# Attention-and-feed-forward tiles woven into the gather turns of a graph layer: 45 of 49 in two halves, three turns a tile, in place of 23 in one piece, six turns a tile

## The chip, the cores and the metric

One core of one Trainium2 chip. The metric is the device time of one execution in microseconds (us): the kernel before took 3227.05 us (median of 3 runs, 3222.12 to 3228.98). The engines that matter are TensorE (PE in the profile; PEld are its weight loads), VectorE (DVE), ScalarE (ACT), GpSimd (POOL), and the queue of SyncE (SP), which issues plain transfers. Each engine works through its own list of instructions in order, and waits on semaphores for the others.

## The reference

One layer of a graph network on 6250 nodes of 512 numbers with 100,000 edges, sorted by destination. Cut to what matters here:

```python
xn = _layernorm(x, axis=-1)
# graph part: for each node the sum of its neighbours' rows, then two products
agg = jax.ops.segment_sum(xn[col], row, num_segments=xn.shape[0])
gnn = relu(xn @ self_w.T + self_b + agg @ neigh_w.T + neigh_b)
# mix part: an attention without softmax over pairs, then a feed-forward block
sa = _flow_attention(_layernorm(xn, g1, be1), ...)      # ends in  o @ Wo + bo
y = xn + sa
h = _layernorm(y, g2, be2)
mix = y + (gelu(h @ W1 + b1) @ W2 + b2)
x = x + gnn + mix
# routed part: 8 experts, the best 2 of each row, weighted
x = x + moe(_layernorm(x))
```

The kernel multiplies by `neigh_w` before it gathers, so that the sum over the neighbours is a sum over rows of `y_d`, one row for each edge.

## The kernel before

The 6250 nodes are 49 tiles of 128 rows. The stages follow each other, with a barrier of all engines between two: the edge list is sorted and split into 834 edge tiles of 128 edges, each of which belongs to one node tile; then come the products for the graph part and the attention's sums over all nodes; then the two stages that the change touches; then the router and the experts. Products are made in three terms of a high and a low part (`split_products`, L180: high by high, high by low, low by high).

**The front stage** (from L1307) takes the first `FRONT` = 26 of the 49 node tiles through the rest of the mix part. For one tile of 128 rows these are: scale the queries (`scaled_q`), transpose them on TensorE (`turn_q`), copy the high part on ScalarE (`high_q`) and make the low part on VectorE (`low_q`), 12 matmuls with the attention's matrix (`attention`), add the row itself (Y), row statistics, on GpSimd 1/sqrt by a power (`root`), normalise (`normal`), transpose (`turn_u`), high and low part, 12 matmuls of 256 columns (`first_products`), bias and gelu, transpose (`turn_hidden`), high and low part, 6 matmuls (`second_products`), and the sum, which goes to `xm_d` in HBM (`mixed`, `store`). A program (`stages`) lets tiles overlap: one tile is in its products while the next is in its transposes.

**The gather stage** (from L1526) makes the sum over the neighbours, and on the side the last `FUSED` = 23 node tiles. It has 139 turns of 6 edge tiles. In a turn GpSimd issues 6 indirect DMAs (L1623; each brings 128 rows of `y_d`, 256 KB, to `gathered`; the row numbers come from a small tile `from8` that VectorE copies each turn, `indices`, L1736), preceded by a tiny operation on `pace` (L1621). VectorE makes 6 one-hot matrices in one operation (`hot`, L1730: it compares `PC`, the numbers 0 to 127 held in a PSUM bank, with `row_f`, each edge's row in its node tile). TensorE multiplies each one-hot matrix by its gathered rows into one of six PSUM banks `PA` (`spread`, L1654; a fp32 matmul is two passes in the profile). VectorE adds each bank to the node tile's sum in SBUF (`add`, L1743). Buffers for gathered rows and one-hot matrices are double: the gathers of turn t wait until the matmuls of turn t-2 are done. The matmul of bank j waits for the add of bank j in the turn before.

The order is written out by hand. One node tile is spread over six turns, the loop runs over tiles, and one PSUM bank `PM` holds everything that a tile needs in turn: transposed queries, attention, transposed rows, first products, transposed hidden rows, second products. So a tile's steps are strictly one after another, and the next tile begins (`turn_q`) when the last has left the bank (`mixed`). `root` stands on GpSimd ahead of the fourth turn's gathers. The lines of the steps in the profile: L1661 `turn_q`, L1671 `turn_u`, L1681 `turn_hidden`, L1748 `scaled_q`, L1753 `xn_with_bias`, L1757 the low parts, L1777 Y, L1781 and L1784 statistics, L1790 `sum_up`, L1795 `normal`, L1801 bias, L1806 `mixed`, L1631 and L1633 `root`.

Of the kernel before, what the change touches and what calls it, by code (L numbers as in the profile page):

```python
# [82 lines left out]
def gps_layer_kernel(nc, x, src, dst, self_wT, self_b, neigh_wT, neigh_b, Wq, bq, Wk, bk, Wv, bv, Wo, bo,  # L83
# [119 lines left out]
    with top:  # L203

        G = Scope()
        FUSED = 23
        FRONT = TILES - FUSED
        STEPS = 6
        assert FUSED * STEPS < ETILES // GRP
# [4 lines left out]
        eps_c, mhalf = consts[:, 0:1], consts[:, 1:2]  # L214
# [19 lines left out]
        row_f = Held.sb("row_f", [P, ETILES])  # L234
# [151 lines left out]
        def merge_levels(e, levels, n):  # L386
# [44 lines left out]
            e.tensor_scalar(row_f[:, :], from_t[:, :], float(N), 2.0 * P, ALU.is_ge, ALU.mult).then_inc(s_table, 1)  # L431
            yield
            e.wait_ge(s_table, 5)
            e.tensor_tensor(row_f[:, :], row_f[:, :], rows.bitcast(I32), ALU.add).then_inc(s_table, 1)
# [3 lines left out]
        with nc.Block() as block:  # L438
# [22 lines left out]
            def _(e):  # L461
# [22 lines left out]
                e.memset(mhalf, -0.5).then_inc(s_cons, 1)  # L484
                e.memset(pace[:, :], 0.0).then_inc(s_cons, 1)
# [5 lines left out]
                e.wait_ge(s_cons, 17)  # L491
# [68 lines left out]
            def _(e):  # L560
# [30 lines left out]
                e.wait_ge(s_cons, 17)  # L591
# [715 lines left out]
        with nc.Block() as block:  # L1307
# [138 lines left out]
            def _(e):  # L1446
# [69 lines left out]
                def mixed(t, s):  # L1516
# [12 lines left out]
        from8 = Ds.two("from8", [P, GRP], I32)  # L1529
# [3 lines left out]
        AL = Ds.sb("AL", [P, C, P], F32R)  # L1533
        HH = Ds.sb("HHf", [P, HC, P], F32R)
# [6 lines left out]
        columns = block_mask  # L1541
        QS, HB = keys[0][:, 0:D], keys[0][:, D:D + HID]
        X, XN = keys[1][:, 0:D], keys[1][:, D:2 * D]
        XM = Ds.sb("XMf", [P, D])[:, :]
        PA = [Ds.ps(f"PA{j}", [P, D]) for j in range(GRP)]
        PC = Ds.ps("PC", [P, P])
        PM = Ds.ps("PM", [P, D])
        PMT = PM[:, :].rearrange("p (c n) -> p c n", n=P)
        s_cols = sem("s_cols")
        s_rowf = sem("s_rowf")  # L1550
        f_from = flow("f_from")
        f_pace = flow("f_pace")
# [11 lines left out]
        flows = [f_from, f_pace, *g_in, f_hot, f_emm, f_add, x_in, xn_in, qs_in, xm_out, f_qs, f_tq, f_qh, f_ql, f_po,  # L1564
                 f_xnb, f_y, f_st, f_mv, f_rs, f_u, f_tu, f_uh, f_ul, f_ph, f_hb, f_hg, f_th, f_hh, f_hl, f_pf, f_sum,
                 f_xm]

        def woven(e, tile):


            with e.Fori(0, FUSED - 1, 1) as m:
                tile(m)
            tile(FUSED - 1)

        with nc.Block() as block:

            @block.sync
            def _(e):
# [8 lines left out]
                def load_x(m, rows=P):  # L1587
                    e.dma_start(X[0:rows, :], tile_rows(x, m + FRONT, rows)).then_inc(x_in.sems[0], 16)

                def store(m):  # L1590
                    e.wait_ge(f_xm.sem, f_xm.after(m))
                    e.dma_start(tile_rows(xm_d, m + FRONT), XM).then_inc(xm_out.sems[0], 16)

                def tile(m, rows=P):
# [920 lines left out]
```

## Time and profile before

| | |
|---|---|
| median of 3 runs | 3227.05 us |
| the profiled execution, its time | 3223.98 us |
| its span, first to last instruction | 3222.1 us |
| busy in the span: PE, DVE, POOL, ACT | 84%, 71%, 43%, 21% |
| mean granted TensorE clock (1 is full speed) | 0.935 |

The span is one execution, taken by the hardware profiler; 1.9 us lie around it. Times in rows are us from the span's start. A row of the timeline gives the start, the duration, the engine, the line, the operation with its output and inputs, how many instructions are merged in the row, and in brackets how long the engine was idle before and what ended that. Operations of one engine overlap a little (a VectorE operation of 0.69 us can be followed 0.61 us after its start), so that what an operation costs in a full list is the distance from start to start.

The front stage's work stands from about 1147 to 1370 us, the gather stage from 1372 to 2477 us, the router and experts behind it.

### The profile page before, as it was taken

What the parts mean: (1) busy time and instruction counts of PE and PEld (TensorE: products, weight loads), DVE (VectorE), ACT (ScalarE), POOL (GpSimd) and SP (SyncE); (2) the same over time, 40 slices, a digit from 0 to 9 for tenths busy, and PEclk for the clock granted to TensorE, in tenths of its full rate; (3) what the DMA queues carried; (4) which work ended last, traced back from release to release, by engine and by line L of the source; (5) the groups of instructions that cost most, each with busy time, mean ns of one, the idle gap of its engine ahead of it and who ended that gap; (6) DMA issues with size and microseconds to landing.
All of it is one profiled execution on the core that took longest, in us unless ns stands there. A gap on an engine that the chain in (4) does not pass through costs nothing. (4 is left out here: it accounts for less than half of the span.)

```text
span 3222.1 us, 47703 instructions
## 1 busy us (share of the span) xinstructions
PE 2716.3 (84%) x11182; PEld 1777.0 (55%) x11183; DVE 2281.6 (71%) x3682; ACT 684.4 (21%) x1216; POOL 1373.7 (43%) x1895
## 2 busy tenths in 40 slices
PE   0499999799788779878889888988986885898998
PEld 0288888455577557633334333333332873777786
DVE  4599977666566358767777777777775668566666
ACT  7044444011111123300000000000000442333332
POOL 1300000000000011177777777777775974555565
PEclk9899999899898989999999999999998557999999
DMA  6144443446466353377777777777777762675564
GB/s 222 41 155 154 147 150 143 179 179 244 168 243 228 135 207 130 111 215 224 220 225 223 220 226 227 223 219 228 225 215 168 255 218 72 233 255 196 188 195 141
DMA packets 257956, 615.96 MB, mean 191 GB/s; under 512 B 32566, under 2 KB 37183, under 8 KB 257880
## 3 DMA queue, kind: packets, MB, share of 16 engines
q0 software_dynamic: 95392, 315.82, 32.4%
q1 hardware_dynamic: 131998, 242.54, 21.7%
q10 hardware_dynamic: 30490, 56.65, 4.8%
q8 instruction: 39, 0.64, 0.1%
q14 instruction: 37, 0.30, 0.0%
HBM read 460.79 MB, written 159.74 MB: 193 GB/s over the span
## 5 line engine op out<-in xcount | busy, mean ns | idle before, releaser
L1654 PE MATMUL PA<-gathered,onehot 128*128 128x512 f32 x1668 | 831.3, 618 | 89.3 <-DMA gathered<-y_d,from 73.2
L1623 POOL DMA_INDIRECT gathered<-y_d,from x834 | 804.8, 965 | 234.5 <-issue 204.6
L1743 DVE TENSOR_TENSOR agg<-agg,PA 128x512 f32 x834 | 571.7, 686 | 263.9 <-PE PA L1654 216.1
L1654 PEld LDWEIGHTS PA<-gathered,onehot 128*128 128x128 f32 x1668 | 279.2, 190 | 551.3 <-DVE agg L1743 310.5
L1350 POOL TENSOR_TENSOR sc_e<-mv_e,consts 128x1 f32<-128x1 f32 x26 | 11.6, 444 | 728.0 <-DVE mv_e L1498 728.0
L938 POOL MEMSET e_acc<- 128x56 f32 x1 | 0.1, 144 | 461.9 <-POOLq L145 461.9
L2455 DVE TENSOR_TENSOR ZLm<-PTZm,ZHm 128x512 fp32r<-128x512 f32 x112 | 77.4, 691 | 151.4 <-ACT ZHm L2433 151.4
L2388 PE MATMUL PHm<-e_hi,ZHm 128*128 x448 | 137.7, 307 | 5.3 <-DVE ZLm L2455 3.8
L1730 DVE TENSOR_TENSOR onehot<-PC,row_f 128x768 f32<-128x768 f32 x139 | 132.2, 951 | 1.4
L2388 PE MATMUL PHm<-e_hi,ZLm 128*128 x448 | 126.4, 282 | 0.0
L2388 PE MATMUL PHm<-e_lo,ZHm 128*128 x448 | 126.2, 282 | 0.0
L2352 POOL DMA_INDIRECT ZX<-zx_d,from_m x112 | 110.0, 983 | 28.4 <-issue 19.6
L1101 DVE TENSOR_TENSOR SOc<-PW,bias_self 128x512 f32<-128x512 f32 x49 | 33.7, 688 | 106.2 <-PE PW L180 106.2
L336 DVE TENSOR_TENSOR keys<-keys 128x512 f32<-128x512 f32 x153 | 108.7, 711 | 0.0
L1116 DVE TENSOR_REDUCE dots<-QA 128x56 f32<-128x3584 f32 x28 | 108.5, 3876 | 0.1
L2406 PE MATMUL PYm<-e_hi,HHm 128*128 x224 | 99.8, 445 | 9.6 <-DVE HLm L2475 4.2
L335 DVE TENSOR_TENSOR keys<-keys 128x512 f32<-128x512 f32 x153 | 105.8, 692 | 0.0
L1713 ACT ACTIVATE AH<-PM 128x512 fp32r<-128x512 f32 x23 | 13.7, 597 | 428.6 <-PE PM L1671 428.6
L2427 ACT ACTIVATE HBm<-HBm,w_m 128x256 f32<-128x256 f32 x112 | 57.1, 510 | 221.6 <-DVE HBm L2449 221.6
L2388 PEld LDWEIGHTS PHm<-e_hi,ZHm 128*128 128x128 f32 x448 | 85.0, 190 | 22.5 <-issue 17.1
L2397 PE MATMUL PTZm<-ident,ZX 128*128 128x128 f32 x448 | 70.2, 281 | 31.5 <-DMA ZX<-zx_d,from_m 31.5
L2461 DVE SCALAR_TENSOR_TENSOR ZX<-e2b_rows,slot_w,ZX 128x512 f32<-128x512 f32 x112 | 84.3, 753 | 14.4 <-issue 7.6
(440 smaller groups left out, 6502.9 us busy)
## 6 DMA issues: line engine op xcount, KB each, us to landing
Qc<-q_d SPq DMA_DIRECT2D x14, 1792.0 KB, 16.3
Kc<-k_d SPq DMA_DIRECT2D x14, 1792.0 KB, 16.2
gathered<-y_d,from POOLq DMA_INDIRECT x834, 3.7
xn_d<-XN SPq DMA_DIRECT2D x49, 256.0 KB, 3.0
q_d<-Q SPq DMA_DIRECT2D x49, 256.0 KB, 2.0
k_d<-K SPq DMA_DIRECT2D x49, 256.0 KB, 2.0
v_d<-V SPq DMA_DIRECT2D x49, 256.0 KB, 2.0
keys<-xn_d ACTq DMA_DIRECT2D x49, 256.0 KB, 5.8
```

The source lines that it names most:

```text
L335: e.tensor_tensor(low, below, above, ALU.min).then_inc(s_sort, 1)
L336: e.tensor_tensor(high, below, above, ALU.max).then_inc(s_sort, 1)
L1116: e.tensor_reduce(dots[s][:, :, i * H:(i + 1) * H], heads(QA), AX.X, ALU.add)\
L1623: e.indirect_dma_start(gathered[s][j][:, :], None, y_d, bass.IndirectOffsetOnAxis(from8[s][:, j:j + 1], 0))\
L1654: e.matmul(PA[j][:, :], onehot[s][:, j, :], gathered[s][j][:, :], start=True, stop=True)\
L1730: e.tensor_tensor(onehot[s][:, :, :], PC[:, :].unsqueeze(1).broadcast_to([P, GRP, P]), row_f[:, bass.ds(GRP * t, GRP)].unsqueeze(2).broadc ...
L1743: e.tensor_tensor(rows, rows, PA[j][:, :], ALU.add).then_inc(f_add.sem, 1)
L2352: e.indirect_dma_start(ZX[s][:, :], None, table, bass.IndirectOffsetOnAxis(from_m[:, s:s + 1], 0))\
L2388: mm = e.matmul(PH[s % 2][:, 0:HID], a[:, s % 2, c, :], b[:, bass.ds(n, 1), c, :].rearrange("p e n -> p (e n)"), start=(c == 0 and i == 0) ...
L2406: mm = e.matmul(PY[s % 2][:, :], a[:, s % 2, m, :], b[:, bass.ds(n, 1), m, :].rearrange("p e n -> p (e n)"), start=(m == 0 and i == 0), st ...
L2455: e.tensor_tensor(ZL[:, s % 2, :, :], PTZ[s % 2][:, :, :], ZH[:, s % 2, :, :].bitcast(F32), ALU.subtract).then_inc(f_zl.sem, 1)
L2461: e.scalar_tensor_tensor(out=ZX[s][:, D:2 * D], in0=e2b_rows[:, bass.ds(n, 1), :].rearrange("p e n -> p (e n)"), scalar=slot_w[:, bass.ds( ...
```

## The change

`FUSED` goes from 23 to 45 and `FRONT` from 26 to 4. A woven node tile takes three turns in place of six, in two halves: in one period of three turns the engines do the first half of tile m (queries, attention, statistics, in the bank `PM` with `AH`, `AL`) and the second half of tile m-1 (feed-forward, in a new bank `PF` with new `UH`, `UL`). 46 periods are 138 of the 139 turns. The PSUM bank `PC` is given up for `PF`: the column numbers are now read from SBUF (`minus_columns`, negated, as `minus_row` is). `indices` and `pace` go from the turns; the gathers read their row numbers from `from_t` directly, each waits for its own matmul of two turns ago, and GpSimd's list is written out turn by turn without a loop. The other engines loop over two periods. XM lies in the memory of `both`, a table that later stages fill.

```diff
-        FUSED = 23
+        FUSED = 45
         FRONT = TILES - FUSED
-        STEPS = 6
+        STEPS = 3
...
+        UH = Ds.sb("UHf", [P, C, P], F32R)
+        UL = Ds.sb("ULf", [P, C, P], F32R)
...
-        PC = Ds.ps("PC", [P, P])
         PM = Ds.ps("PM", [P, D])
+        PF = Ds.ps("PFf", [P, D])
...
+        def periods(e, period):
+            period(0, 0)
+            period(1, 1)
+            with e.Fori(2, FUSED - 3, 2) as m:
+                period(m, 0)
+                period(m + 1, 1)
+            for m in range(FUSED - 3, FUSED + 1):
+                period(m, m % 2)
...
                 def gather(t, s):
-                    e.wait_ge(f_emm.sem, f_emm.freed(t))
-                    e.wait_ge(f_from.sem, f_from.after(t))
-                    e.wait_ge(f_pace.sem, f_pace.after(t - 1))
-                    e.tensor_tensor(pace[:, 1:2], zeros[:, 0:1], zeros[:, 1:2], ALU.add).then_inc(f_pace.sem, 1)
                     for j in range(GRP):
+                        e.wait_ge(f_emm.sem, f_emm.after(t - 2, j + 1))
                         e.indirect_dma_start(gathered[s][j][:, :], None, y_d,
-                                             bass.IndirectOffsetOnAxis(from8[s][:, j:j + 1], 0))\
+                                             bass.IndirectOffsetOnAxis(from_t[:, GRP * t + j:GRP * t + j + 1], 0))\
...
+                for t in range(turns):
+                    if t % STEPS == 0 and 0 < t <= STEPS * FUSED:
+                        root(t // STEPS - 1)
                     gather(t, t % 2)
...
                 def turn_q(m):
                     e.wait_ge(f_qs.sem, f_qs.after(m))
-                    e.wait_ge(f_xm.sem, f_xm.after(m - 1))
+                    e.wait_ge(f_y.sem, f_y.after(m - 1))
...
                 def turn_u(m):
                     e.wait_ge(f_u.sem, f_u.after(m))
+                    e.wait_ge(f_xm.sem, f_xm.after(m - 1))
...
+                def period(m, s):
+                    t = m * STEPS
+                    behind = {}
+                    if attends(m):
+                        behind[2] = lambda: turn_q(m)
+                    if feeds(m):
+                        behind[4] = lambda: turn_u(m - 1)
+                    spread(t, s, behind)
+                    behind = {}
+                    if attends(m):
+                        behind[0] = lambda: attention(m)
+                    if feeds(m):
+                        behind[3] = lambda: first_products(m - 1)
+                    spread(t + 1, 1 - s, behind)
+                    behind = {}
+                    if feeds(m):
+                        behind[1] = lambda: turn_hidden(m - 1)
+                        behind[5] = lambda: second_products(m - 1)
+                    spread(t + 2, s, behind)
...
+                def period(m, s):
+                    t = m * STEPS
+                    hot(t + 1, 1 - s)
+                    add(t, 0)
+                    add(t, 1)
+                    if not known(m) or m >= 2:
+                        mixed(m - 2)
+                    add(t, 2)
+                    add(t, 3)
+                    if attends(m):
+                        low_q(m)
+                    add(t, 4)
+                    add(t, 5)
+                    if attends(m):
+                        xn_with_bias(m)
+
+                    hot(t + 2, s)
+                    add(t + 1, 0)
+                    add(t + 1, 1)
+                    if feeds(m):
+                        low_u(m - 1)
+                        sum_up(m - 1)
+                    add(t + 1, 2)
+                    add(t + 1, 3)
+                    if attends(m):
+                        y_of(m)
+                    add(t + 1, 4)
+                    if feeds(m):
+                        bias(m - 1)
+                    add(t + 1, 5)
+                    if attends(m):
+                        y_statistics(m)
+
+                    hot(t + 3, 1 - s)
+                    add(t + 2, 0)
+                    add(t + 2, 1)
+                    if not known(m) or m + 1 < FUSED:
+                        scaled_q(m + 1)
+                    add(t + 2, 2)
+                    add(t + 2, 3)
+                    if feeds(m):
+                        low_hidden(m - 1)
+                    add(t + 2, 4)
+                    add(t + 2, 5)
+                    if attends(m):
+                        normal(m)
...
-                    e.tensor_tensor(onehot[s][:, :, :], PC[:, :].unsqueeze(1).broadcast_to([P, GRP, P]),
-                                    row_f[:, bass.ds(GRP * t, GRP)].unsqueeze(2).broadcast_to([P, GRP, P]),
+                    e.tensor_tensor(onehot[s][:, :, :], minus_columns[:, :].unsqueeze(1).broadcast_to([P, GRP, P]),
+                                    minus_row[:, bass.ds(GRP * t, GRP)].unsqueeze(2).broadcast_to([P, GRP, P]),
                                     ALU.is_equal).then_inc(f_hot.sem, 1)
```

The first `period` is TensorE's (`behind[j]` runs right after the matmul of bank j), the second VectorE's. The three turns of a period are called A, B and C below.

GpSimd, inside a tile. Before, `root` stands between the third and the fourth turn of a tile, and `pace` before each turn's gathers:

```order
L1631 TENSOR_TENSOR sc_f<-mv_f,consts 128x1
L1632 ISA
L1633 TENSOR_TENSOR rs_f<-sc_f,consts 128x1
L1618 ISA
L1619 REGISTER_ALU
L1621 TENSOR_TENSOR pace<-zeros 128x1
L1623 DMA gathered_0<-y_d,from 128x512
L1623 DMA gathered_1<-y_d,from 128x512
```

The same place now:

```order
L1636 DMA gathered_4<-y_d,from_t 128x512
L1636 DMA gathered_5<-y_d,from_t 128x512
L1644 TENSOR_TENSOR sc_f<-mv_f,consts 128x1
L1646 TENSOR_TENSOR rs_f<-sc_f,consts 128x1
L1636 DMA gathered_0<-y_d,from_t 128x512
L1636 DMA gathered_1<-y_d,from_t 128x512
```

`pace` and the register instructions are gone, and `root` comes every 18 gathers in place of every 36: after the turn in which the tile's statistics are made there is one more turn of gathers, then `root`, then the next period's.

TensorE, the first turn of a tile and the attention. Before, the attention (`PM<-wmix`) followed the six matmuls of the turn in which the queries were transposed:

```order
L1661 MATMUL PM<-ident,keys 128x128 x4
L1653 REGISTER_ALU
L1654 MATMUL PA<-gathered_3,onehot 128x512
L1653 REGISTER_ALU
L1654 MATMUL PA<-gathered_4,onehot 128x512
L1653 REGISTER_ALU
L1654 MATMUL PA<-gathered_5,onehot 128x512
L180 MATMUL PM<-wmix_hi,AH 128x512
```

Now the transposes of the tile before (`PFf<-ident,ksum`, `turn_u`) and the first matmul of the next turn stand ahead of it:

```order
L1660 MATMUL PA<-gathered_3,onehot 128x512
L1659 REGISTER_ALU
L1660 MATMUL PA<-gathered_4,onehot 128x512
L1678 REGISTER_ALU
L1680 MATMUL PFf<-ident,ksum 128x128 x4
L1659 REGISTER_ALU
L1660 MATMUL PA<-gathered_5,onehot 128x512
L1656 REGISTER_ALU
L1659 ISA
L1660 MATMUL PA<-gathered_0,onehot 128x512
L180 MATMUL PM<-wmix_hi,AH 128x512
```

So the attention of tile m needs the seventh gather behind `root` of tile m-1.

## Rows read from the trace of the kernel before

**Rows 1.** Busy us by stretch: PE, PEld, DVE, ACT, POOL, clock, DMA, GB/s.

```profile
1382.60:2438.60 1056.00, 945.77 (x2520) 403.20 (x2518) 808.15 (x1374) 45.06 (x90) 824.43 (x989) 1.00 0.74 222
2500.00:2600.00 100.00, 85.70 (x393) 82.61 (x394) 66.98 (x195) 44.81 (x98) 90.52 (x165) 0.50 0.76 255
```

**Rows 2.** Lines L1493 and L1519: count, min/median/max ns, first and last start.

```profile
L1493 DVE TENSOR_TENSOR Ye<-PO,keys x26: 690/692/693, 1155.3 to 1351.4; 128x512 f32<-128x512 f32 x26
...
L1519 DVE TENSOR_TENSOR XMe<-PF,XMe x26: 671/678/692, 1180.6 to 1368.8; 128x512 f32<-128x512 f32 x26
```

**Rows 3.** Timeline of GpSimd in one tile: start, duration, operation, idle before.

```profile
1812.36 0.94 POOL L1623 DMA_INDIRECT gathered<-y_d,from  x1 [0.30 <-issue]
1813.67 0.96 POOL L1623 DMA_INDIRECT gathered<-y_d,from  x1 [0.15 <-issue]
...
1819.93 0.95 POOL L1623 DMA_INDIRECT gathered<-y_d,from  x1 [0.30 <-issue]
1820.89 0.21 POOL L1631 TENSOR_TENSOR sc_f<-mv_f,consts 128x1 f32<-128x1 f32 x1
1821.17 0.57 POOL L1633 TENSOR_TENSOR rs_f<-sc_f,consts 128x1 f32<-128x1 f32 x1
...
1822.08 1.00 POOL L1623 DMA_INDIRECT gathered<-y_d,from  x1 [0.17 <-issue]
1823.39 1.42 POOL L1623 DMA_INDIRECT gathered<-y_d,from  x1 [0.30 <-issue]
1825.12 1.02 POOL L1623 DMA_INDIRECT gathered<-y_d,from  x1 [0.30 <-PE PA L1654]
```

**Rows 4.** Timeline of VectorE in the same tile.

```profile
1813.88 0.69 DVE L1743 TENSOR_TENSOR agg<-agg,PA 128x512 f32 x1 [1.47 <-PE PA L1654]
...
1817.66 0.69 DVE L1781 BATCH_NORM_STATS2 stats_f<-qsum 128x6 f32<-128x512 f32 x1
1818.39 0.18 DVE L1784 BATCH_NORM_AGGREGATE mv_f<-stats_f 128x2 f32<-128x6 f32 x1
...
1820.94 0.95 DVE L1730 TENSOR_TENSOR onehot<-PC,row_f 128x768 f32<-128x768 f32 x1
1821.80 0.68 DVE L1743 TENSOR_TENSOR agg<-agg,PA 128x512 f32 x1
1822.71 0.69 DVE L1743 TENSOR_TENSOR agg<-agg,PA 128x512 f32 x1 [0.23 <-DVE agg L1743]
1823.32 0.68 DVE L1790 TENSOR_TENSOR XMf<-keys,qsum 128x512 f32<-128x512 f32 x1
1823.94 0.69 DVE L1743 TENSOR_TENSOR agg<-agg,PA 128x512 f32 x1
```

**Rows 5.** Timeline of TensorE and its weight loads in the same tile.

```profile
1806.79 0.42 PEld L1661 LDWEIGHTS PM<-ident,keys 128*128 128x128 f32 x4 [1.56 <-DVE XMf L1806]
...
1809.79 0.50 PE L180 MATMUL PM<-wmix_hi,AH 128*128 128x512 f32 x1
...
1812.71 6.17 PE L1654 MATMUL PA<-gathered,onehot 128*128 128x512 f32 x14
...
1813.14 0.19 PEld L1654 LDWEIGHTS PA<-gathered,onehot 128*128 128x128 f32 x1 [0.24 <-issue]
...
1813.56 0.19 PEld L1654 LDWEIGHTS PA<-gathered,onehot 128*128 128x128 f32 x1 [0.24 <-issue]
```

**Rows 6.** The gathers, L1623: durations in ns, and us from issue to landing.

```profile
L1623 POOL DMA_INDIRECT gathered<-y_d,from x834: 942/949/1462, 1374.4 to 2464.5; - x167
...
DMA to landing us min/median/max: 3.3/3.7/10.6
```

**Rows 7.** Adds, L1743, whole stage; and, timeline, the first of turn 135.

```profile
L1743 DVE TENSOR_TENSOR agg<-agg,PA x834: 670/686/690, 1382.6 to 2476.3; 128x512 f32 x167
...
2438.59 0.68 DVE L1743 TENSOR_TENSOR agg<-agg,PA 128x512 f32 x1
```

**Rows 8.** The page's group of L1623: busy us, mean ns, idle before.

```profile
L1623 POOL DMA_INDIRECT gathered<-y_d,from x834 | 804.8, 965 | 234.5 <-issue 204.6
```

More of the change, by code:

```diff
@@ L1811, in turn @@
+                e.wait_ge(s_cols, 1)
+                hot(0, 0)
+                scaled_q(0)
+                periods(e, period)
+                for t in range((FUSED + 1) * STEPS, turns):
+                    if t + 1 < turns:
+                        hot(t + 1, (t + 1) % 2)
                     for j in range(GRP):
                         add(t, j)
-                        if j == 1 and after_two:
-                            after_two()
-                        if j == 3 and after_four:
-                            after_four()
@@ L1817, in turn @@
-                    if ahead and not (isinstance(t, int) and t + 2 >= turns):
-                        indices(t + 2, s)
-                def first_half(m):
-                    turn(m * STEPS + 1, 1, lambda: y_of(m), lambda: y_statistics(m))
-                    turn(m * STEPS + 2, 0, lambda: sum_up(m), lambda: normal(m))
-                    turn(m * STEPS + 3, 1, lambda: low_u(m))
-                def tile(m):
-                    first_half(m)
-                    turn(m * STEPS + 4, 0, lambda: bias(m), lambda: scaled_q(m + 1))
-                    turn(m * STEPS + 5, 1, lambda: low_hidden(m), lambda: xn_with_bias(m + 1))
-                    turn(m * STEPS + 6, 0, lambda: mixed(m), lambda: low_q(m + 1))
@@ L1831, in _ @@
-                indices(0, 0)
-                indices(1, 1)
-                hot(0, 0)
-                scaled_q(0)
-                xn_with_bias(0)
-                turn(0, 0, None, lambda: low_q(0))
-                with e.Fori(0, FUSED - 1, 1) as m:
-                    tile(m)
-                last = FUSED - 1
-                first_half(last)
-                turn(last * STEPS + 4, 0, lambda: bias(last))
-                turn(last * STEPS + 5, 1, lambda: low_hidden(last))
-                turn(last * STEPS + 6, 0, lambda: mixed(last), ahead=last * STEPS + 7 < turns)
@@ L1844, in _ @@
-                for t in range(last * STEPS + 7, turns):
-                    turn(t, t % 2, ahead=t + 1 < turns)
+                        if t == (FUSED + 1) * STEPS and j == 1:
+                            mixed(FUSED - 1)
         Ds.close()
```

169 lines of the change are left out of this document (78 added, 91 removed).

## The prediction

> **What bounds the kernel now.** I read the busy time by stretch first. In the gather stage, from the first add of turn 0 to the first add of turn 135, three engines are near their limit: TensorE 946 of 1056 us, GpSimd 824, VectorE 808, at a granted clock of 1.00 [rows 1]. Busy shares don't say which one binds; the timeline of GpSimd does. A gather takes 0.95 us there and 0.30 us pass before the next, so one costs 1.25 us; six with the `pace` between two turns (1.31 us from gather to gather in place of 1.25) are 7.56 us, and `root` with what follows it comes once per tile: from the gather before it to the one behind it 2.15 us [rows 3]. Then the second gather behind `root` lasts 1.42 us and the first and third some 1.0, against a median of 0.949 [rows 3, 6]. So a tile of six turns costs GpSimd 6 x 7.56 + 0.84 + 0.6 = 46.8 us. The stretch of 135 turns, 22.5 tiles, took 1056.1 us [rows 7], 46.9 a tile. GpSimd issues gathers without a stop: it is the bound, and the woven tiles are free. The front stage is a pipeline: 26 tiles, one each 7.84 us by the starts of Y, 7.53 by those of the final sum [rows 2].
>
> **What the change removes.** 22 tiles leave the front stage: 22 x 7.84 = 172 us by Y, 166 by the final sum, which catches up while the pipeline drains. I take 170. Filling and draining are paid by the remaining four as by the 26.
>
> **What it adds: three turns, call them a period, must now hold a whole tile on every engine.** The kernel before needs 3 x 7.82 = 23.47 us for three turns [rows 7]. What each engine needs now:
>
> GpSimd: 18 gathers at 1.25 = 22.5. `root` is 0.85 us from sc's start to rs's end and some 0.15 to the next gather, in place of 0.30: +0.72 with the 0.02 ahead of it. The slower gathers behind it: +0.05 and +0.07 surely, +0.47 if the second one's delay stays: 23.4 to 23.8 us [rows 3]. `pace` and `indices` are worth only 0.06 us a turn on GpSimd, the copy on VectorE was hidden.
>
> VectorE, from start to start [rows 4]: a one-hot operation 0.86, an add followed by an add 0.91, an add followed by something else 0.61, something else of 512 columns 0.62. So an operation put between two adds costs only 0.3 net, since it covers the add's own waiting. A period has 3 one-hots (2.6), 8 adds before an add (7.3), 10 others (6.1), seven operations of 512 columns (4.3), two of 256 (0.9, estimated), statistics (0.73 and some 0.25) and the normalisation (0.55, estimated): 22.7 us.
>
> TensorE: the passes of a fp32 matmul follow 0.43 apart, so 36 passes are 15.4; attention 2.9 from its first matmul to the next gather's, which counts one pass of waiting; first products half as many columns, second products half as many matmuls, some 1.45 each; ten transposes at 0.1 [rows 5]: 22.2 us.
>
> All three stand within 1.5 us of the 23.47 that a period takes today, so no engine alone makes it longer by much. What can is a loop through several. I followed one from the end of the attention of tile m, all in us after it, with TensorE's first pass at 0:
> - the add of turn B's bank 1 starts 1.17 later (1812.71 to 1813.88) [rows 4, 5]. VectorE then does that add, `low_u`, `sum_up`, two adds, Y, add, bias, add at the distances above: 0.61 + 0.62 + 0.62 + 0.91 + 0.61 + 0.62 + 0.61 + 0.45 + 0.61, so the statistics start at 6.8 and end 0.91 later, at 7.7;
> - GpSimd's `root` waits for them: 0.85, and 0.15 to the next gather: 8.7;
> - six gathers of turn A go ahead of the one that the attention waits for: 1.31 + 1.73 + 1.32 as in rows 3 and three at 1.25 = 8.1: the seventh starts at 16.8;
> - it lands 3.7 later [rows 6]: 20.5. Its two passes 0.86, then the attention 2.9: 24.3.
>
> The other way round this loop, through turn C (VectorE makes `low_hidden` some 12.8 after 0, TensorE's second products wait for it from about 11.2, then turn A's six matmuls, two sets of transposes, one matmul of B and the attention), I get 23.9. So the loop over `root` decides, at 24.3.
>
> **The one-hot operation's operand** is the unknown. `PC` was in PSUM; now both inputs are in SBUF. In the trace such an operation holds a gather: `sum_up` reads SBUF twice, starts at 1823.32, and the gather issued at 1823.39 takes 1.42 us in place of 0.95, to about the end of what it overlaps [rows 3, 4]; the one-hot with `PC` at 1820.94 delays nothing of that size. Bounds for the price of a one-hot: zero, if it always falls between two gathers' starts, and 0.8 us, if it always covers one. In the loop above one of the three one-hots (turn B's, behind turn A's adds) and `scaled_q` lie between `root` and the seventh gather; the 0.47 in the sum stands for one hit. I add half a hit more, 0.4: **24.7 us a period**, between 24.3 and 25.1. The Trainium skill, page "SBUF — State Buffer", section "SBUF: two separate sides", has a rule for this that speaks against the change: a VectorE instruction with two SBUF inputs contends with a GpSimd instruction that reads SBUF, and whichever starts first keeps the shared port for the whole instruction. By that rule the gather at 1823.39, which has to read its row numbers from SBUF, waits, and that is what the row shows; the page adds that `tensor_tensor` was not seen to stall a DMA issued from GpSimd, and there the row differs.
>
> **The sum,** against the profiled execution's 3224. The front stage: -170. The gather stage: until the first add 8 us pass as before (1374.4 to 1382.6), and the last four turns, in which the gathers land late (up to 10.6 us after issue) and not GpSimd's issue sets the pace, keep their 38 us (2438.6 to 2476.3 and one add) [rows 6, 7]. The 45 periods between: 45 x 24.7 = 1112 in place of 1056: +55. The extra transfers of a tile, four of 256 KB a period beside 18 gathers of 256 KB, are 22 in 24.7 us, 234 GB/s; the stretch moves 222 today, and 2500 to 2600 us has 255 [rows 1]: hidden. 3224 - 170 + 55 = 3109; the median of the runs shown lies 3 above that execution: **3112 us**. Its own range, for 24.2 to 25.5 a period and 166 to 172 off the front: 3085 to 3150.
>
> **The rivals.**
> 1. GpSimd alone stays the bound: the buffers of two turns let it run ahead of `root`, and a period is 23.4. Then 45 x 23.4 = 1053, -3: 3224 - 170 - 3 + 3 = 3054. For it: `root` never waited for the statistics in the tile shown (the aggregate ends at 1818.57, `root` starts at 1820.89 right behind a gather) [rows 3, 4]. Against it: that had three turns' work behind a bank that stands still half of the tile, and now only one turn lies between.
> 2. The port: each of the three one-hots covers a gather's start for 0.8 us, and each of the three operations that read SBUF twice (`scaled_q`, `xn_with_bias`, `sum_up`) for 0.5: 23.4 + 2.4 + 1.5 = 27.3 us a period. 45 x 27.3 = 1229, +172: 3229, no gain at all; half of these hits give 25.3 and 3140. For it: the 1.42. Against it: 1.25 us from start to start of the gathers leaves room, and the median of 0.949 over 834 gathers says that most of today's operations of that kind miss [rows 6].
> 3. The other side: TensorE's granted clock falls to the lower of its levels (1.2 of 2.4 GHz) in the gather stage. For it: from 2500 to 2600 us the clock is 0.50 although TensorE is busy 86% of the time, and the new order has TensorE wait in each period ahead of the second products. Against it: 1.00 through the whole stretch today at 90% busy [rows 1]. At the lower level the 22 us of passes are 44, 19 more than a period has. The gain that is left, 115 us, is gone when 6 of the 45 periods run so; from there the kernel is slower than before. If a third of them do, 15 x 19 = 285: 3112 + 285 = 3397.
>
> That fewer tiles are woven than said is no case: the order shows a `root` each 18 gathers.
>
> **How the numbers follow.** Forecast 0.56. Rival 1 0.20 (3040 to 3085). Rival 2 0.16, spread from 3150 to 3229. Rival 3 0.08. Less than 0.2% either way, 6 us, can't be told from no change by a measurement of this kernel. Only the end of rival 2 falls there, 0.02; rival 3 is slower: 0.08. Faster: 0.90. The range leaves out the tail of rival 1 below 3045, the end of rival 2 above 3185, and rival 3: 3045 to 3185.
>
> **What would show it.** In the profile after: the front stage's Y four times and not 26, the gather stage about 170 us earlier. In the stage GpSimd idle ahead of `root`, waiting for the statistics, about 0.9 us in each period (24.7 less 23.8): that is the loop. If it never waits there and gathers stand 1.25 apart throughout, rival 1 holds. If the gathers' mean duration goes from 0.965 [rows 8] to 1.1 or more, the port is dearer than I took it. A period of 24.7 reads as 8.2 us a turn; TensorE should wait ahead of the second products for `low_hidden`, 1 to 2 us. The forecast is wrong if the period lies outside 24.2 to 25.5, or if another stage's length changes.

## The result

The changed kernel takes 3272.49 us (median of 4 runs, 3267.97 to 3276.29), the kernel before, run beside it, 3226.98: a ratio of 1.0141, 95% interval 1.0128 to 1.0154. It is 45 us slower; 3112 was forecast, so 160 us are missing.

The front stage did what was forecast. Its Y stands there four times, and the first add of the gather stage comes at 1206.4 us in place of 1382.6 [rows 2, 7], 176 us earlier. Behind the gather stage nothing changed (745 us from the last add's end to the end of the span before, 744 after). All that was lost lies between the first and the last add: 1316.7 us in place of 1093.7 [rows 7], 223 more where 55 were expected.

```profile
L1494 DVE TENSOR_TENSOR Ye<-PO,keys x4: 692/692/692, 1156.1 to 1176.8; 128x512 f32<-128x512 f32 x4
...
L1765 DVE TENSOR_TENSOR agg<-agg,PA x834: 673/687/691, 1206.4 to 2523.1; 128x512 f32 x167
```

By stretch (columns as in rows 1) none of the three busy engines is nearer its limit than before. TensorE's busy share fell to 86% of 1000 us, and the granted clock, 1.00 in this stage before, is 0.93:

```profile
1400.00:2400.00 1000.00, 858.12 (x2650) 456.41 (x2648) 723.21 (x1182) 69.85 (x140) 674.52 (x696) 0.93 0.67 202
```

The groups of the page (busy us and mean ns, then idle us before and what ended it) show who waits. GpSimd sits idle 161.8 us ahead of `root`, 3.6 a tile; a gather's mean went from 0.965 [rows 8] to 0.996, and `root`'s first operation takes 0.94 us where it took 0.21 [rows 3]. VectorE sits idle 111.8 us ahead of the one-hot operation, where nothing waited before:

```profile
L1636 POOL DMA_INDIRECT gathered<-y_d,from_t x834 | 830.4, 996 | 249.1 <-issue 195.3
...
L1756 DVE TENSOR_TENSOR onehot<-block_mask,minus_row 128x768 f32<-128x768 f32 x139 | 132.8, 955 | 111.8 <-PE PA L1660 59.9
...
L1644 POOL TENSOR_TENSOR sc_f<-mv_f,consts 128x1 f32<-128x1 f32 x45 | 42.4, 942 | 161.8 <-DVE mv_f L1807 161.8
```

The distances between the 45 `root`s are 28.5 us in the mean, not 24.7, and in the loop they alternate: about 26.3, then about 31. The engines' loops hold two periods, so the long one is the one with the backward branch. VectorE's timeline there:

```profile
1827.55 0.54 DVE L1818 TENSOR_SCALAR ksum<-qsum,mv_f,rs_f 128x512 f32<-128x512 f32 x1
1833.80 0.96 DVE L1756 TENSOR_TENSOR onehot<-block_mask,minus_row 128x768 f32<-128x768 f32 x1 [5.71 <-issue]
```

`normal` is the last operation of the loop's body, the one-hot operation its first. 4.7 to 7.2 us pass between them behind each of the 19 backward branches. The trace names an add's matmul as the releaser in 11 of the 19, and nothing ("issue") in the others. TensorE is what suffers next: it waits for the sum of the second products (`mixed`), which stands behind the one-hot operation in VectorE's list, and its granted clock is 0.68 and 0.63 in the ten us from 1833 on, in which that wait ends, and 1.00 around them:

```profile
1837.16 1.11 PE L1680 MATMUL PFf<-ident,ksum 128*128 128x128 f32 x4 [4.45 <-DVE both L1829]
```

```profile
1828.00:1833.00 5.00, 4.71 (x14) 1.71 (x12) 0.09 (x1) 0.60 (x1) 3.78 (x5) 1.00 0.76 202
1833.00:1838.00 5.00, 0.84 (x4) 0.84 (x5) 3.60 (x6) 0.00 (x0) 4.09 (x4) 0.68 0.85 261
1838.00:1843.00 5.00, 5.00 (x13) 2.67 (x12) 4.37 (x7) 0.60 (x1) 3.78 (x5) 0.63 0.80 256
1843.00:1848.00 5.00, 5.00 (x22) 3.17 (x21) 2.76 (x5) 0.00 (x0) 2.44 (x3) 1.00 0.65 200
```

One more row differs: the queue that brings instructions. From 1400 to 2330 us it moved 85 packets of some 8 KB (queue: packets, MB, share), 2 before. In the idle time shown, one packet came between 1828 and 1829 us and one between 1831 and 1832.

```profile
q14 instruction: 85, 0.70, 0.2%
```

### The profile page after: what moved, and what is told of

Read it like the earlier page. It is cut to its first block and busy times, and to the rows that moved or that the text cites. A ratio compares the mean times of both kernels' runs of the same rounds, so it can differ in the third digit from the quotient of the medians.

```text
span 3267.6 us, 46359 instructions
## 1 busy us (share of the span) xinstructions
PE 2711.2 (83%) x11182; PEld 1830.8 (56%) x11183; DVE 2263.7 (69%) x3542; ACT 660.8 (20%) x1195; POOL 1393.9 (43%) x1757
## 5 line engine op out<-in xcount | busy, mean ns | idle before, releaser
L1636 POOL DMA_INDIRECT gathered<-y_d,from_t x834 | 830.4, 996 | 249.1 <-issue 195.3
L1660 PEld LDWEIGHTS PA<-gathered,onehot 128*128 128x128 f32 x1668 | 313.0, 201 | 391.7 <-issue 276.3
L1351 POOL TENSOR_TENSOR sc_e<-mv_e,consts 128x1 f32<-128x1 f32 x4 | 1.5, 367 | 583.2 <-DVE mv_e L1499 583.2
L1756 DVE TENSOR_TENSOR onehot<-block_mask,minus_row 128x768 f32<-128x768 f32 x139 | 132.8, 955 | 111.8 <-PE PA L1660 59.9
L1726 ACT ACTIVATE AH<-PM 128x512 fp32r<-128x512 f32 x45 | 26.9, 597 | 480.6 <-PE PM L1669 480.6
L1735 ACT ACTIVATE keys<-keys 128x256 f32<-128x256 f32 x45 | 18.7, 417 | 506.7 <-DVE keys L1824 506.7
L1644 POOL TENSOR_TENSOR sc_f<-mv_f,consts 128x1 f32<-128x1 f32 x45 | 42.4, 942 | 161.8 <-DVE mv_f L1807 161.8
L1680 PE MATMUL PFf<-ident,ksum 128*128 128x128 f32 x180 | 36.0, 335 | 78.3 <-DVE both L1829 78.3
```

The source lines that it names most:

```text
L1636: e.indirect_dma_start(gathered[s][j][:, :], None, y_d, bass.IndirectOffsetOnAxis(from_t[:, GRP * t + j:GRP * t + j + 1], 0))\
L1660: e.matmul(PA[j][:, :], onehot[s][:, j, :], gathered[s][j][:, :], start=True, stop=True)\
L1756: e.tensor_tensor(onehot[s][:, :, :], minus_columns[:, :].unsqueeze(1).broadcast_to([P, GRP, P]), minus_row[:, bass.ds(GRP * t, GRP)].unsq ...
```

## The experiments

**Theory A:** VectorE's loop no longer stays in the engine's instruction memory, so that the code at the target of the backward branch is fetched in each iteration. **Theory B:** the new order makes VectorE wait for TensorE or for registers there. And independently of these: is the period without the branch, 26.3 us and not 24.7, really set by the loop over `root`?

By the compiled lists, VectorE's loop has 332 instructions (316 before), its branch included, and begins at number 1662 (1553 before). The expectations count without the instructions that only wait for a semaphore: 314 and 307, beginning at 1236 and 1137; what that changes stands at e9. Tiny memsets ahead of the loop (each writes one column of a buffer that nobody reads) move it and change nothing else: in e1, e5 and e6 the first `root` starts within 1.2 us of where it was, in the kernel before (e2, e12) 4 to 7 us later. In the runs with memsets the first edit is always this one, with another count:

```diff
+        filler = Ds.sb("filler", [P, 128])
...
+                for i in range(100):
+                    e.memset(filler[:, i:i + 1], 0.0)
                 e.wait_ge(s_cols, 1)
                 hot(0, 0)
```

**The changed kernel, loop moved by 100 (e1).**

> The changed kernel with 100 tiny memsets put on VectorE ahead of the gather stage's loop, nothing else; the loop's instructions on VectorE then begin 100 places later in its list and lie in two blocks of 256 instructions, counted from the list's start, where the changed kernel's lie in three. Theory A: VectorE's idle time of 4.7 to 7.2 us once per loop iteration (19 times, 112 us in all) is the fetching of instructions after the loop's backward branch, and it comes because two blocks are held and the loop needs three. Then the idle time ahead of the one-hot operation goes, the instruction queue's 0.88 MB in the stage fall to about the 0.02 MB of the kernel before, TensorE's granted clock in the stage goes back to 1.00, the periods all take about 26.3 us, and the time is about 3272 - 20 x 4.7 = 3180 us (3160 to 3195). Theory B: VectorE waits there for TensorE (the trace names it in 11 of 19 rows) or for the registers of the loop. Then the shift changes nothing: 3272 us.

Measured: 3184.0 us, ratio 0.987 (0.9854 to 0.9887). So nearly 90 us hung on where the loop lies, and theory B falls: the order of work is the same. But the idle time was not gone, it was 3.1 us in place of 5.8, and the packets were as many (92). The clock is back at 0.99 (1250 to 2350 us).

**The kernel before, loop moved by 110 (e2).**

> The kernel before with 110 tiny memsets on VectorE ahead of the gather stage's loop, so that its loop, which lies in two blocks of 256 instructions, lies in three. Theory A (instructions are fetched anew after the backward branch): VectorE now idles some 5 us in each of its 22 iterations, the instruction queue moves near 1 MB in the stage in place of 0.02, and the kernel gets slower; how much depends on what GpSimd can make up, between 0 and 22 x 5 = 110 us; my value is 60, 3287 us. Theory B (the idle time belongs to the new order of work): 3227 us, no stall, no instruction traffic.

Measured: 3287.0 us, 1.0192 (1.0175 to 1.0209). The old order now idles 3.3 to 4.5 us an iteration and moves 91 packets:

```profile
L1733 DVE TENSOR_TENSOR onehot<-PC,row_f 128x768 f32<-128x768 f32 x139 | 132.4, 952 | 76.9 <-PE PA L1655 76.9
```

That the row names TensorE is the trace's guess: with 110 memsets fewer there is no such wait.

**VectorE's part without a loop (e4):** `periods(e, period)` replaced by `for m in range(FUSED + 1): period(m, m % 2)`, on VectorE alone.

> The changed kernel with VectorE's part of the gather stage written out for all 46 periods, no loop and no backward branch on VectorE; the other engines as they are. Theory A: no branch, no idle time ahead of the one-hot operation, about the shifted kernel's time (3160 to 3195), although the instruction queue now moves about as many bytes as in the changed kernel or more, in order. Rival: fetching itself limits VectorE; then it idles at the block borders too, and the time stays at 3230 to 3272. Theory B (a wait for TensorE): 3272.

Measured: 3206.1 us, 0.9939. No idle time ahead of the one-hot operation. So it is the branch; but the list read in order is 20 us dearer than the loop in a good place, as e15 below shows again.

**Placed like the kernel before (e5, 157 memsets; e6, 29; e12, the kernel before with 128).**

> The changed kernel with 157 tiny memsets on VectorE ahead of the gather stage's loop: the loop's first instruction then has the same place in its block of 256 instructions as in the kernel before. The shift by 100 left 3.1 us of idle time ahead of the one-hot operation in each iteration and as many instruction packets as without it, so that counting blocks alone did not say where the loop must lie. Theory A (place decides whether the loop stays in VectorE's instruction memory): at the place at which the kernel before has no idle time this one has none either, the instruction queue moves under 0.15 MB from 1400 to 2330 us (GpSimd's written-out list), every period is like those of the shifted kernel without a branch, 25.9 us, and the time is 3184 - 20 x 1.2 = 3160 us. Rival: the loop is longer than the one before by 7 instructions and is read anew wherever it lies; then 3.1 to 5.7 us of idle time stay and the time is 3184 to 3272.

> The same with 29 memsets: the loop's first instruction has the same place in a piece of 128 instructions (8 KB, the size of the instruction queue's packets) as in the kernel before, but lies in the other half of a block of 256. If pieces of 128 decide, no idle time and about 3160 us as with 157. If blocks of 256 decide, the idle time stays, 3.1 or 5.7 us an iteration, and the time is 3184 to 3272.

> The kernel before with 128 memsets ahead of its loop, in place of 110: the loop is shifted by one whole piece of 128 instructions. Theory: the place within a piece decides, and the memsets themselves cost nothing that shows: no idle time, no instruction traffic, 3225 us. Rival: the memsets or the shift over a block of 256 cost by themselves, as with 110: 3287.

Measured: 3185.9, 3188.0 and, for the kernel before, 3230.6 us (1.0006, 0.9996 to 1.0016). In all three the idle time is gone, and the instruction queue is nearly silent (e5: 7 packets in the stretch with 85):

```profile
L1757 DVE TENSOR_TENSOR onehot<-block_mask,minus_row 128x768 f32<-128x768 f32 x139 | 132.5, 953 | 1.5
```

157 memsets and 29 differ by 128 instructions, and so do 128 and none. So the place modulo 128 instructions (8 KB in the compiled list, the size of one packet) decides, and the memsets cost nothing that shows. Theory A stands. The size of 3160 fell: without idle time the period is 26.6 us, as in e1 with 3.1 us. The wait of 3 us was covered.

**Is it "three packets' worth"? (e9, 55 memsets, with `root` moved as in e7)**

> The run that took 3080 us (root behind three gathers, 157 memsets), with 55 memsets. Theory: what VectorE keeps is pieces of 128 instructions, and the loop runs without fetching where it touches three of them. All runs so far fit this if the real list begins 15 to 33 instructions earlier than the list that I count: shifts of 29 and 157 touch three pieces, 0 and 100 four. A shift of 55 then touches three as well: no idle time, 3080 us. Rival: it must lie as in the kernel before (29, 157) for another reason: idle time of 3.1 to 5.7 us an iteration, 3130 to 3190.

Measured: 3186.3 us where e7 has 3080.6; idle time 3.8 to 4.8 us an iteration. The expectation missed, but by its count and not by its rule: it had left out the instructions that only wait for a semaphore. By the full count, in pieces of 128 from the list's start, every loop that was fetched anew touches four pieces, and every loop that was not touches three:

| kernel | first instruction's place in its piece | instructions | pieces | fetched |
|---|---|---|---|---|
| before, e12 | 17 | 316 | 3 | no |
| e5, e6, e7, e8 | 27 | 332 | 3 | no |
| e13, e14 | 27 | 334 | 3 | no |
| e9 | 53 | 332 | 4 | yes |
| e1, e3 | 98 | 332 | 4 | yes |
| the changed kernel, e11 | 126 | 332 | 4 | yes |
| e2 | 127 | 316 | 4 | yes |
| e10 | 25 | 392 | 4 | yes |

e9 misses by one instruction: 53 + 332 = 385, and three pieces are 384. The rule is read off these runs; none was made to test it. The Trainium skill, page "Runtime: NRT & Kernel Launch", section "Instruction fetch mechanics", has the mechanism: a taken branch whose target is not among the two blocks of 256 instructions held must wait for a DMA. The stall and its packets agree. Read as "the loop must lie in two blocks of 256", it differs from the runs: counted from the list's start the changed kernel's loop lies in two and is fetched, and no other start of the blocks makes that true for before, e5, e6, e12 and false for the changed kernel, e1 and e2. The runs decide.

**`root` behind three gathers (e3 with 100 memsets, e7 with 157, e11 with none).**

```diff
                     for j in range(GRP):
+                        if j == 3 and t % STEPS == 0 and 0 < t <= STEPS * FUSED:
+                            root(t // STEPS - 1)
                         e.wait_ge(f_emm.sem, f_emm.after(t - 2, j + 1))
...
-                    if t % STEPS == 0 and 0 < t <= STEPS * FUSED:
-                        root(t // STEPS - 1)
```

> The shifted kernel (100 memsets) with root of the tile placed behind the third gather of the period's first turn on GpSimd in place of ahead of the first. Theory: without the idle time the period is still set by the loop over root (attention, statistics, root, seven gathers, attention), 26.3 us in the periods without the idle time, with GpSimd waiting 1.5 us for the statistics. Then root behind three gathers takes its three gathers out of the loop and the period falls to what GpSimd and VectorE need, 23.5 to 24.5 us: 80 to 125 us less than the shifted kernel, 3055 to 3100 if that one is at 3180. Rival: GpSimd or VectorE alone already sets 26 us (dearer root, dearer one-hot rows, gathers held up); then the time is that of the shifted kernel within 10 us.

> 157 memsets, and root placed on GpSimd behind the third gather of the period's first turn, as in the run with 100 memsets that took 3132 us. Theory: without any idle time at the branch and with three gathers out of the loop over root the period is what the engines need, 24.5 us: 3132 - 44 x 0.9 = 3092 us. Rival: at 25.4 the period is already set by one engine (VectorE's list or TensorE's), and the idle time of 3 us was hidden: 3120 to 3132.

> The changed kernel with root behind the third gather and no memsets, so that the loop's idle time of 5.7 us stays. If the two causes add: 3272 less what moving root gave at the good place (3186 - 3080 = 106) is 3166. If idle time that was partly covered by the wait in the loop over root is now paid in full (as the 3.1 us cost nothing with root in front, and 2.6 of 3.1 us with root behind): 3080 + 20 x 5.2 = 3184. If moving root is worth nothing while the idle time is there: 3272.

Measured: 3132.2 (0.9715), **3080.6 (0.955, 0.9534 to 0.9566)** and 3253.2 us (1.007). At the good place, moving `root` by three gathers takes 105 us off e5: the loop over `root` was what set 26.6. e7 beats both kernels. Its period is 24.2 us, `root` waits in none of 45, TensorE's clock is 1.00 at 94% busy:

```profile
1250.00:2300.00 1050.00, 989.01 (x3284) 534.18 (x3284) 895.52 (x1471) 85.77 (x172) 812.83 (x870) 1.00 0.78 237
```

```profile
L1639 POOL DMA_INDIRECT gathered<-y_d,from_t x834 | 833.2, 999 | 249.0 <-issue 171.9 <-PE PA L1661 77.1
...
L1647 POOL TENSOR_TENSOR sc_f<-mv_f,consts 128x1 f32<-128x1 f32 x45 | 10.5, 233 | 1.1
```

18 gathers at 0.999 + 0.30 and `root` at 0.8 are 24.2: now GpSimd's issue is the bound. With the idle time left in place (e11, 5.3 to 7.4 us) the same edit gave 19 us, not 105; the next runs are about that.

**What a wait of VectorE costs (e13, e14):** e7 with one more operation at the start of each iteration, no fetching.

```diff
                     t = m * STEPS
+                    if not known(m) and s == 0:
+                        e.tensor_reduce(filler[:, 160:208], minus_columns[:, :].unsqueeze(1).broadcast_to([P, 48, P]), AX.X, ALU.add)
                     hot(t + 1, 1 - s)
```

> The run that took 3080 us (157 memsets, root behind three gathers) with one more operation on VectorE at the start of each loop iteration, a sum over 48 x 128 numbers of one SBUF tile that nobody uses, some 6.4 us (an estimate: 6144 columns at the pace of the 768 columns of a one-hot operation would be 7.6 us, less what an operation costs by itself). No instruction is fetched. Theory: any wait of VectorE of this length makes TensorE wait ahead of the transposes for the sum of the second products, its granted clock falls to the lower level for some us behind the wait, and an iteration gets longer by more than the wait, as in e11 (5.8 us cost 8.7): 3080 + 20 x 9 = 3260 us. Rival: the fetching itself does the additional harm; then an iteration gets longer by the operation less 0.5 us of slack, 3080 + 20 x 6 = 3200 us.

> The same with a sum over 24 x 128 numbers, some 3.2 us. Theory: TensorE's wait is short, its clock stays at the higher level, and an iteration gets longer by the wait less some slack, as with the 3.0 us of idle time in e3 (2.6): 3080 + 20 x 2.7 = 3134 us. Rival: the price is a fixed multiple of the wait, 1.5: 3176 us.

Measured: 3223.2 and 3132.7 us; the operations took 6.55 and 3.35 us. Twenty of them: 7.1 us an iteration for 6.55, 2.6 for 3.35. The short one costs what 3.1 us of fetching cost 19 times (e3, also 52 us over e7). The long one costs more than its length, but less than my 9. Behind it TensorE's wait is 5.17 us, and its clock falls to the lower level and comes back:

```profile
1930.22 1.12 PE L1681 MATMUL PFf<-ident,ksum 128*128 128x128 f32 x4 [5.17 <-DVE both L1830]
```

```profile
1930.00:1935.00 5.00, 4.78 (x10) 2.62 (x11) 4.40 (x8) 0.60 (x1) 3.21 (x4) 0.50 0.86 232
1935.00:1940.00 5.00, 5.00 (x17) 3.39 (x16) 1.76 (x4) 0.00 (x0) 1.83 (x2) 0.87 0.44 135
1940.00:1945.00 5.00, 5.00 (x22) 2.94 (x21) 4.68 (x9) 0.42 (x1) 1.74 (x2) 1.00 0.48 127
```

In e11 the clock falls twice in an iteration, right behind TensorE's wait of 5.24 us, and again some 20 us later behind a wait of 1.96 us ahead of the second products:

```profile
1894.58 1.11 PE L1680 MATMUL PFf<-ident,ksum 128*128 128x128 f32 x4 [5.24 <-DVE both L1829]
...
1915.12 0.50 PE L180 MATMUL PFf<-w_hi,HHf 128*128 128x512 f32 x1 [1.96 <-DVE HLf L1792]
```

```profile
1895.00:1900.00 5.00, 5.00 (x12) 2.71 (x11) 3.85 (x7) 0.60 (x1) 3.32 (x4) 0.57 0.77 243
1900.00:1905.00 5.00, 5.00 (x20) 3.08 (x19) 2.97 (x6) 0.00 (x0) 1.89 (x3) 1.00 0.32 97
1915.00:1920.00 5.00, 4.88 (x10) 2.72 (x11) 3.45 (x6) 0.00 (x0) 3.78 (x5) 0.66 0.64 190
```

Over 1250 to 2300 us the clock is 0.92 in e11, 0.95 in e13, 0.99 in e14 and 1.00 in e7. So a large part of the price of a wait lies in the wait that TensorE gets from it and in the slow stretch behind that, and comes without any fetching too. Fetching costs more than that in two runs: e11 pays 9.1 us for 6.0 (173 us over e7, by 19) where e13 pays 7.1 for 6.55, and e9 pays 5.6 for 4.3 (106 us by 19). The 0.03 between the clocks of e11 and e13 is 31 us over that stretch, about 1.7 an iteration (an estimate). Why the second fall comes in e11, and whether fetching does harm of its own beyond the clock, stays open.

**The port (e8: the one-hot operation of turn C behind that turn's first two adds; e10: six operations of 128 columns with a scalar for each partition in its place, on e7 with 120 memsets).**

> 157 memsets, root where the change has it, and the one-hot operation of the period's last turn placed on VectorE behind that turn's first two adds; in the changed kernel it starts right behind the statistics, when GpSimd starts root. Theory (port): the one-hot operation reads SBUF twice and holds root's first operation, 0.95 us in place of 0.20; behind the adds it no longer covers it, root's first operation falls to 0.2 us, and as the loop over root sets the period, each is 0.75 us shorter: 34 us less than the run with 157 memsets alone. Rival: root's first operation is long for another reason (its operand, its wait) or the loop doesn't decide; within 8 us of that run.

> The run that took 3080 us, with the one-hot matrices made by six operations of 128 columns with a scalar for each partition in place of one of 768 columns with two inputs; 120 memsets, since the loop is longer by 60 instructions. Theory (port): an operation with one full SBUF input no longer holds GpSimd, the mean of a gather falls from 1.00 to 0.95 us and, as GpSimd's list (18 gathers and root, no waits) is the 24.2 us of a period, the period falls by 0.9 to 23.3: 3040 us. Rivals: the price is VectorE's access to SBUF as such and the gathers stay at 1.00, 3080; or VectorE's list gets too long by six operations of 0.2 us in place of one of 0.86 us three times a period (+1 us, 24.6 us with the other 21 operations) and becomes the bound, 3090 to 3110. If the loop no longer fits, idle time ahead of the first one-hot operation shows it.

Measured: 3189.6 us, against 3185.9 of e5: nothing gained. But `root`'s first operation did fall to 0.18 us in the mean, and the one-hot operation, now from 1838.60 to 1839.55, lengthens a gather instead:

```profile
1836.41 0.19 POOL L1645 TENSOR_TENSOR sc_f<-mv_f,consts 128x1 f32<-128x1 f32 x1 [1.46 <-DVE mv_f L1808]
...
1838.73 1.63 POOL L1637 DMA_INDIRECT gathered<-y_d,from_t  x1 [0.30 <-issue]
```

That gather still is one of the six ahead of the attention, so the loop got no shorter. e10 took 3199.8 us. The gathers' mean fell to 0.965 as the port theory wants, but idle time of 3.1 us an iteration was there (the longer loop did not fit), and the six operations are 1.75 us of VectorE's time in place of 0.95. Even the loop's periods without the branch took 26.3 us, those ahead of the loop 23.8 to 24.5; why stays open. As a faster kernel it failed; for the port it speaks:

```profile
L1639 POOL DMA_INDIRECT gathered<-y_d,from_t x834 | 804.9, 965 | 256.3 <-issue 180.0 <-PE PA L1661 76.3
...
L1758 DVE TENSOR_SCALAR onehot<-block_mask,minus_row 128x128 f32<-128x128 f32 x834 | 179.4, 292 | 61.5 <-PE PA L1661 53.5 <-issue 6.3
```

Gather by gather the traces show the port more directly. In the kernel before, whose one-hot operation reads `PC` in PSUM, a gather that overlaps a one-hot lasts 0.951 us in the mean and another 0.970; in e7, with both inputs in SBUF, 1.116 and 0.956; in e10 0.994 and 0.955.

The rule that the prediction cited of the Trainium skill's page "SBUF — State Buffer" (section "SBUF: two separate sides") agrees with e8: whichever instruction starts first keeps the port for its length. The one-hot starts 0.13 us ahead of the gather there, and the gather lasts 0.68 us longer than 0.95.

**No loop at all, with `root` moved (e15).**

> Root behind the third gather, no memsets, and VectorE's part written out for all 46 periods, without a loop. Theory: fetching in order is nearly free, as it was with root in front (3206 us against 3186 with the loop well placed): 3080 to 3100 us. Rival: with a period of 24.2 us the blocks come too late, VectorE waits at their borders about 1 us a period, and the time is 3125 us or more.

Measured: 3101.8 us, 0.9619 (0.9603 to 0.9635), 21 above e7. From 1205 to 2330 us no wait of VectorE without a releaser is longer than 0.4 us; the gathers' mean is 1.024 in place of 0.999, which for 18 gathers is 0.45 us a period, the whole difference (24.67 against 24.23). The trace has the lengthening on the gathers that overlap a one-hot operation (176 at 1.256 us in the mean, in e7 223 at 1.116), the others are nearly the same (0.962 and 0.956); why they are hit harder was not tested. Written out, the kernel depends on no lucky place.

## Why the prediction was wrong

By its own steps:
- **Front stage, -170:** 176. The rest of the program unchanged: right.
- **Engines alone, 23.4 to 23.8 on GpSimd, 22.7 on VectorE, 22.2 on TensorE:** e7, where GpSimd waits for nothing at `root`, shows 24.2 on GpSimd. That GpSimd needs most was right; the gathers are 0.03 dearer each (mean 0.999 for 0.965). The sums for the other two stand alone in no run.
- **The loop over `root` decides:** right, e7 shows it, and GpSimd waits ahead of `root` as forecast (2.0 us in the mean of e5, where 0.9 was said). **Its size, 24.3 and with the port 24.7, failed:** it is 26.6. The rows of e5 (GpSimd, TensorE, VectorE, one loop):

```profile
1809.90 0.96 POOL L1645 TENSOR_TENSOR sc_f<-mv_f,consts 128x1 f32<-128x1 f32 x1 [2.84 <-DVE mv_f L1808]
...
1811.69 1.01 POOL L1637 DMA_INDIRECT gathered<-y_d,from_t  x1 [0.18 <-PE PA L1661]
...
1819.39 0.95 POOL L1637 DMA_INDIRECT gathered<-y_d,from_t  x1 [0.30 <-PE PA L1661]
```

```profile
1824.91 1.12 PE L1661 MATMUL PA<-gathered,onehot 128*128 128x512 f32 x2 [1.72 <-DMA gathered<-y_d,from_t]
1825.46 0.80 PE L180 MATMUL PM<-wmix_hi,AH 128*128 128x512 f32 x1
...
1828.67 2.74 PE L1661 MATMUL PA<-gathered,onehot 128*128 128x512 f32 x6
```

```profile
1829.84 0.69 DVE L1766 TENSOR_TENSOR agg<-agg,PA 128x512 f32 x1 [2.98 <-PE PA L1661]
...
1836.27 0.18 DVE L1808 BATCH_NORM_AGGREGATE mv_f<-stats_f 128x2 f32<-128x6 f32 x1
```

```profile
1836.48 0.96 DVE L1757 TENSOR_TENSOR onehot<-block_mask,minus_row 128x768 f32<-128x768 f32 x1
...
1836.53 0.96 POOL L1645 TENSOR_TENSOR sc_f<-mv_f,consts 128x1 f32<-128x1 f32 x1 [2.26 <-DVE mv_f L1808]
```

| term | forecast | e5 |
|---|---|---|
| `root` to the first gather | 1.0 | 1811.69 - 1809.90 = 1.8 |
| six gathers | 8.1, with the port 8.5 | 1819.39 - 1811.69 = 7.7 |
| seventh gather's start to its matmul | 3.7 | 1824.91 - 1819.39 = 5.5 |
| that matmul | 0.86 | 0.55 |
| attention | 2.9 | 1828.67 - 1825.46 = 3.2 |
| to the next `root` | 7.7 | 1836.53 - 1828.67 = 7.9 |

  The term that was mis-sized is the landing of the seventh gather. The 3.7 of [rows 6] is the median of all gathers, counted from the start of the gather's instruction. This gather lands 5.4 us after its start (5.15 in the median of the 45 tiles), and TensorE starts 0.1 behind that. Half a us and one us after its start SyncE issues two of the tile's plain transfers, the next queries and the store:

```profile
1819.91 0.33 SPq L1595 DMA_DIRECT2D keys<-q_d  x1
1820.44 0.35 SPq L1606 DMA_DIRECT2D xm_d<-both  x1
```

  The last number below is us from issue to landing (median): first the four gathers right behind `root`, then what is issued from 1819.3 to 1823.3:

```profile
gathered<-y_d,from_t POOLq DMA_INDIRECT x4, 3.6
```

```profile
keys<-q_d SPq DMA_DIRECT2D x1, 256.0 KB, 5.1
xm_d<-both SPq DMA_DIRECT2D x1, 256.0 KB, 5.2
gathered<-y_d,from_t POOLq DMA_INDIRECT x4, 5.4
```

  Over e5's whole stage it is the same: gathers with no plain transfer moving in the 4 us behind their start land in 3.7 us (median of 228), those with 200 KB or more of them in 4.9 (131). No run moved these transfers, so that they are the cause is read from the rows and not tested. The port's hit came where the sum had not put it, on `root`'s first operation (0.96 in place of 0.21, beside the one-hot operation that starts 0.05 ahead of it), and not on the six gathers. Together 1.9 us over 24.7, 45 times: 85 us; e5 lies 74 above 3112.
- **VectorE's list, counted operation by operation, as if a loop's branch were free, failed:** the second half, 86 us (3272 - 3186). I had its rows only in the kernel before, in which the loop happened to lie well. The sum put the branch at nothing: neither its target's place nor the instruction queue stands in it.
- **Clock 1.00:** it fell to 0.93, but as a consequence. With the idle time gone it is 0.99 (e5) at the same order. Rival 3 named the symptom with another cause.
- **Transfers hidden:** by their rate, yes (237 GB/s in e7 at 24.2 us a period). In the loop that binds, no: the gather beside two of them landed 1.7 us later than the 3.7 of the sum.
- **Rival 1, GpSimd as the bound,** is what e7 is; **rival 2, the port,** costs about 1.3 us a period in e5, 0.75 at `root` and 0.6 on the gathers (mean 0.981 where 0.949 was counted, 18 times), not 3.9.

## What to carry to other kernels

When an edit changes the number of instructions in or ahead of a loop, look at the instruction queue's packets and at the idle time ahead of the loop body's first operation, on each engine: a few memsets may decide over 3% (e9 and e7). Count every instruction of the list, those that only wait too. In a loop of waits, take the landing of the very transfer that stands in the loop, with what else is in flight at that moment, and not the median of all. And break the longest loop first: `root` three gathers later was worth 105 us, but only 19 while another wait was in the same period.

## What I had not expected of the hardware

- A backward branch cost VectorE 2.4 to 7.4 us of idle time, or none, by the loop's place in pieces of 128 instructions, for loops of 316 and 332.
- The traces put more than half of these waits down to TensorE, and only the comparison with the moved loop shows that it is fetching.
- A wait of TensorE of about 5 us was followed by five us at a granted clock of 0.50 (e13) and 0.57 (e11), at or near the lower level of 1.2 GHz, and a wait of 6.55 us on VectorE cost 7.1 where one of 3.35 cost 2.6.
- Code read in order, with no branch, left VectorE without such waits.
- A gather of 256 KB landed 3.4 to 3.7 us after its start when it moved alone with other gathers, and 5.4 when two plain transfers of 256 KB were issued within 1.1 us behind it.
